# Another order of the last layer's seven products and of its loads, in a macaron block with Strassen-Winograd products

### Which function is being tuned?

```python
def ffn(x):                       # weights are +1 or -1, from bool arrays k0, k1, k2
    h = concat([x, -x], -1)
    h = relu(s0 * (h @ w(k0))) * 2      # 2048 -> 4096
    h = relu(s1 * (h @ w(k1))) * 2      # 4096 -> 4096
    return s2 * (h @ w(k2))             # 4096 -> 1024   (L2)
x = x + 0.5 * ffn(layernorm(x))
x = x + causal_linear_attn(layernorm(x), Wq, Wk, Wv, Wo, bo)
x = x + 0.5 * ffn(layernorm(x))
```

### What does the change do?

In hp 1 to 3 the order of L2 becomes P1, P2, P4, P6, P7, P5, P3. P4 is third, in banks of its own (3, 4, 5, 7), and P6 and P7 use the banks of P1 and P2. The 28 pieces of `hid` are requested one or two at a time after named steps of L1 and of L2, in the order A11, A12, A22, A21. The residual pages are requested from the end of P2 on. In hp 1 and hp 2 the pages of the norms, and the attention's weights in hp 1, wait for other events, in part for S3 instead of S4. In hp 0 the first four weight chunks of L2 are loaded in the order 1, 2, 3, 0, and the wait for `f_op` stands before two chunks only. VectorE's sums follow the new order.

```diff
+L2N_P = ("P1", "P2", "P4", "P6", "P7", "P5", "P3")
+L2N_V = (3, 4, 5, 7)
+L2N_BANK = (L2_X, L2_X, L2N_V, L2_X, L2_X, L2_Z, L2_Z)
+HID_AT = {1: ("A6", "B0", "B1", "P3b", "P3b", "B2", "B3", "P4a", "P4a", "B5", "P4b",
+              "B6", "B6", "B6")}
+HID_AT[2] = HID_AT[3] = ("A6", "B0", "B1", "C1", "B2", "B3", "C3", "B4", "B5", "C5", "P4b",
+                         "C6", "C6", "C6")
...
             def load_chunk(hp, r):
...
-                if hp == 0:
+                if hp == 0 and r in (N1, N1 + 7):
                     e.wait_ge(f_op, 4 * NP_)
...
-                    for q in range(4):
+                    for q in (1, 2, 3, 0) if r == N1 and hp == 0 else range(4):
                         load_chunk(hp, r + q)
...
             def load_pg2(m):
-                e.wait_ge(mmp, p2(2, *((2, 0), (2, 2), (3, 0))[m]))
-                e.wait_ge(sdn, n_s(2, "S4"))
+                e.wait_ge(mmp, p2(2, 1, 3))
+                e.wait_ge(sdn, n_s(2, "S4" if m == 2 else "S3"))
...
-            def load_hid(hp, q, g0, g1, name):
-                e.wait_ge(mmp, m1(hp, NP_ - 1, name))
-                e.wait_ge(hst_st[q], 16 * 7 * hp)
-                for g in range(g0, g1, 2):
+            def load_hid(hp, k0, k1):
+                for k in range(k0, k1):
+                    q, g = (A11, A12, A22, A21)[k // 7], k % 7 * 2
+                    if k < len(HID_AT[hp]):
+                        e.wait_ge(mmp, m1(hp, NP_ - 1, HID_AT[hp][k]))
+                    elif (k - len(HID_AT[hp])) % 2 == 0:
+                        e.wait_ge(mmp, p2(hp, 0, (k - len(HID_AT[hp])) // 2))
+                    if g == 0:
+                        e.wait_ge(hst_st[q], 16 * 7 * hp)
                     e.dma_start(out=hidn[q][:, g:g + 2, :],
...
             def load_xh(hp, t):
-                    e.wait_ge(mmp, p2(hp, t // 4, t % 4))
+                    e.wait_ge(mmp, p2(hp, 1, (3, 3, 4, 5, 5, 6, 7, 7)[t]))
...
             def l2(hp):                              # TensorE
+                        elif j == 0 and p == "P4" and hp >= 1:
+                            e.wait_ge(m1a, n_m1a(hp, NP_ - 1, "r22"))
+                            e.wait_ge(hid_in[A22], 112 * hp)
-                        if hp >= 1 and p == "P1":
+                        if hp >= 1 and p in ("P1", "P4"):
                             wait_last_read(e, hp, b)
-                        elif hp >= 1 and p == "P6" and j < 3:
-                            wait_last_read(e, hp, b)
+                        elif hp >= 1 and p == "P6":
+                            e.wait_ge(l2d, n_l2d(hp, f"c11{j}"))
+                        elif hp >= 1 and p == "P5":
+                            e.wait_ge(l2d, n_l2d(hp, "c210" if j == 3 else f"u3{j + 1}"))
...
+            def l2_new(hp):                          # VectorE
...
+                s_of(hp, "S1")
+                s_of(hp, "S2")
+                for j in range(4):
+                    e.wait_ge(mmp, p2(hp, 1, j))
+                    e.wait_ge(xh_in[j], 16 * (hp + 1))
+                    stt(c11[j], X[j], c11[j]).then_inc(l2d, 1)
+                    if j == 1:
+                        s_of(hp, "S3")
+                s_of(hp, "S4")
+                for j in range(4):
+                    e.wait_ge(mmp, p2(hp, 3, j))
+                    e.wait_ge(l2a, n_l2a(hp, j))
+                    e.wait_ge(l2d, n_l2d(hp, f"g12{j - 1}" if j else "c113"))
+                    stt(u, X[j], e1x[j]).then_inc(l2d, 1)
+                    e.wait_ge(l2d, n_l2d(hp, f"u2{j}"))
+                    add(c12[j], u).then_inc(l2d, 1)
+                for j in range(4):
+                    e.wait_ge(mmp, p2(hp, 2, j))
+                    e.wait_ge(xh_in[4 + j], 16 * (hp + 1))
+                    stt(c21[j], V[j], c21[j]).then_inc(l2d, 1)
...
```

More of the change, by code:

```diff
@@ L373, in build_program @@
     hst_st = [S(f"hst_st{q}") for q in range(4)]
-    hid_in = [S("hid_in0"), S("hid_in1")] + 2 * [S("hid_in23")]
+    hid_in = [S(f"hid_in{q}") for q in range(4)]
     b_in = [S(f"b_in{k}") for k in range(3)]
@@ L419, in build_program @@
         + [w + str(j) for w in ("c21", "c22", "c12") for j in range(4)])}
+    L2ND = {n: k + 1 for k, n in enumerate(
+        [f"c11{j}" for j in range(4)] + [w + str(j) for j in range(4) for w in ("u2", "g12")]
+        + [f"c21{j}" for j in range(4)]
+        + [w + str(j) for j in range(4) for w in ("u3", "g22", "g21")]
+        + [w + str(j) for w in ("c22", "c12") for j in range(4)])}
     def n_l1a(hp, g, what):
@@ L528, in n_l2d @@
     def n_l2d(hp, what):
-        return 36 * hp + L2D[what]
+        return 36 * hp + (L2ND if hp >= 1 else L2D)[what]
     def n_l2a(hp, j):
@@ L721, in load_chunk @@
                     i, q = (r - l1_chunks(hp)) // 4, (r - l1_chunks(hp)) % 4
+                    i = L2_P.index(L2N_P[i]) if hp >= 1 else i
                     e.dma_start(out=wl2[:, w, :, :], in_=k2c_d[i][:, q * 2048:(q + 1) * 2048]
@@ L971, in load_xa @@
                     e.wait_ge(mmp, p2(1, 1, 3))
-                    e.wait_ge(sdn, n_s(1, "S4"))
                     wait_l1_end(e, 1, "d")
@@ L1001, in l2 @@
                         load_xa(t)
+                    e.wait_ge(sdn, n_s(1, "S3"))
                     load_w(wk, 1, wko_in)
-                    e.wait_ge(mmp, p2(1, 2, 3))
+                    e.wait_ge(sdn, n_s(1, "S4"))
                     load_w(wv, 2, wv_in)
@@ L1087, in _ @@
                         else:
-                            load_hid(hp, A11, 0, 8, "A6")
-                            load_hid(hp, A11, 8, 14, "B1")
+                            load_hid(hp, 0, 3)
                         if hp == 1:
@@ L1098, in _ @@
                         else:
[L1099 to L1106, removed]
+                            load_hid(hp, 3, 28)
                 l2(hp)
@@ L1134, in transposes2 @@
                 if k == 3:
-                    wait_last_read(e, 2, 7)
+                    e.wait_ge(l2d, n_l2d(2, "c213"))
                 e.wait_ge(tr_evac, 8 + k - 3)
@@ L1185, in l0 @@
                                 e.wait_ge(l2d, n_l2d(hp - 1, f"c12{L2_Z.index(b)}" if b in L2_Z
-                                                     else f"c21{L2_Y.index(b)}"))
+                                                     else f"c21{L2N_V.index(b)}"
+                                                     if b in L2N_V else "u30"))
                             lo, hi = (256 * half, 256 * half + 256) if hp == 0 and step == 2                                 else (0, 512)
@@ L1399, in l2 @@
                 order = [*range(SPILL, NG), *range(SPILL)] if hp == 0 else [*range(NG)]
-                for i, p in enumerate(L2_P):
+                for i, p in enumerate(L2N_P if hp >= 1 else L2_P):
                     for j in range(4):
-                        b = L2_BANK[i][j]
+                        b = (L2N_BANK if hp >= 1 else L2_BANK)[i][j]
                         if j == 0 and p in s_of:
@@ L1442, in l2 @@
                                 e.wait_ge(refilled, 16 * SPILL)
-                            m = e.matmul(bank[b],
+                            m = e.matmul(banks8[b],
                                          a_of[p][:, pos2(hp, g), j * 128:(j + 1) * 128],
                                          wl2[:, slot(hp, r), g % 4, :],
-                                         start=(i in (0, 2, 5) and k == 0),
+                                         start=(i in ((0, 2, 3, 5) if hp >= 1 else (0, 2, 5))
+                                                and k == 0),
                                          stop=(k == NG - 1), skip_group_check=True)
@@ L2422, in s_of @@
                     else:
-                        e.wait_ge(hid_in[A21], 224 * hp)
+                        e.wait_ge(hid_in[A21], 112 * hp)
+                        e.wait_ge(hid_in[A22], 112 * hp)
                     e.tensor_tensor(out=S_OF["S1"], in0=a[A21], in1=a[A22], op=ALU.add
@@ L2434, in s_of, with stt, add @@
                 e.tensor_tensor(out=S_OF[what], in0=x, in1=y, op=ALU.subtract).then_inc(sdn, 1)
+            def l2_new(hp):
+                sc = deriv[:, 2:3]
+                def stt(out, x, y):
+                    return e.scalar_tensor_tensor(out=out, in0=x, scalar=sc, in1=y,
+                                                  op0=ALU.mult, op1=ALU.add)
+                def add(cols, x):
+                    return e.tensor_tensor(out=cols, in0=cols, in1=x, op=ALU.add)
+                c11, c12 = ([xh[:, XS[t], n:n + 512] for t in range(4)] for n in (0, 512))
+                c21, c22 = ([xh[:, XS[t], n:n + 512] for t in range(4, 8)] for n in (0, 512))
+                e1x = [tl2[:, k, :] for k in E1_OF]
+                X, V, Z = ([banks8[k] for k in ks] for ks in (L2_X, L2N_V, L2_Z))
+                u = tl2[:, U3, :]
+                s_of(hp, "S1")
[18 more added lines that the diff above has]
+                    stt(c21[j], V[j], c21[j]).then_inc(l2d, 1)
+                if hp == 1:
+                    a_stats(0, 0)
+                    a_stats(0, 1)
```

(36 more changed lines are left out.)

### What did one profiled run look like?

The page is one execution under the profiler, slowest core; times in us unless marked ns, Lnnn a source line. Parts: engine busy times, 40 slices in busy tenths (PEclk is TensorE's granted clock), DMA queues, the critical chain, the costliest instruction groups (busy, mean ns, idle before and its releaser), DMA issues.

```text
span 2599.7 us, 44069 instructions; the slowest of 8 cores (2575.8 to 2599.7 us)
## 1 busy us (share of the span) xinstructions
PE 2559.3 (98%) x15593; PEld 1465.5 (56%) x15626; DVE 1541.7 (59%) x1899; ACT 716.2 (28%) x1145; POOL 296.0 (11%) x525
## 2 busy tenths in 40 slices
PE   9999999999999999989999999999999999999999
PEld 4444444444456667634444447777754447777754
DVE  8677767587897777565887434343437344333453
ACT  4544444302411111203555331111110331111110
POOL 0022222200001111301000000000020000000020
PEclk9999999999999999999999999999999999999999
DMA  8586657678336665874543304454576304545583
GB/s 222 151 231 193 188 160 205 170 214 221 75 120 192 183 192 182 233 257 122 130 97 84 98 25 120 140 156 152 152 245 220 110 21 141 155 149 155 153 268 114
DMA packets 237764, 415.82 MB, mean 160 GB/s; under 512 B 74480, under 2 KB 121584, under 8 KB 237040
## 3 DMA queue, kind: packets, MB, share of 16 engines
q1 hardware_dynamic: 185712, 225.27, 31.3%
q0 software_dynamic: 50544, 183.54, 22.5%
q10 hardware_dynamic: 1296, 4.20, 0.4%
HBM read 297.83 MB, written 118.49 MB: 160 GB/s over the span
## 4 chain that ended last, share of the span: by engine, by line
PE 88%; DVE 4%; DMA 4%; issue 2%; ACT 1%; DVEq 0%; POOL 0%; SPq 0%; ACTq 0%; POOLq 0%
PE ps L1349 21%; PE ps L1309 14%; PE ps L1443 14%; PE ps L1279 13%; PE ps L1189 12%; PE ps L1475 7%; PE ps L1378 4%; PE ps L1242 3%; DMA wl<-k2c_scr 2%; DMA hid<-hid_scr 1%; DVE wl L2133 0%; PE ps L1469 0%; DVE ex L2161 0%; PE ps L1490 0%; PE ps L1508 0%
## 5 line engine op out<-in xcount | busy, mean ns | idle before, releaser
L1309 PE MATMUL ps<-act,wl 128*128 128x512 f16 x1792 | 403.4, 379 | 1.0 <-ACT act L1646 1.0
L1279 PE MATMUL ps<-act,wl 128*128 128x512 f16 x1792 | 387.5, 379 | 2.4 <-DVE tmp L2234 1.3
L1349 PE MATMUL ps<-act,wl 128*128 128x256 f16 x3072 | 361.8, 273 | 0.4 <-DMA wl<-k1c_scr 0.4
L1349 PEld LDWEIGHTS ps<-act,wl 128*128 128x128 fp8e4 x3072 | 300.5, 98 | 57.2 <-issue 0.7
L1279 PEld LDWEIGHTS ps<-act,wl 128*128 128x128 fp8e4 x1792 | 175.1, 98 | 214.7 <-issue 4.2
L1309 PEld LDWEIGHTS ps<-act,wl 128*128 128x128 fp8e4 x1792 | 175.2, 98 | 191.7 <-issue 1.5
L1349 PE MATMUL ps<-ex,wl 128*128 128x256 f16 x2304 | 276.6, 274 | 5.0 <-DVE wl L2133 2.3
L1443 PE MATMUL ps<-wl,act 128*128 128x512 fp8e4 x1152 | 257.8, 385 | 12.6 <-DVE act L2434 7.5
L1349 PEld LDWEIGHTS ps<-ex,wl 128*128 128x128 fp8e4 x2304 | 225.9, 98 | 32.7 <-issue 6.0
L1189 PE MATMUL ps<-xnf,d0v 128*128 128x512 f16 x1024 | 221.7, 379 | 0.0
L1443 PEld LDWEIGHTS ps<-wl,act 128*128 128x128 f16 x1152 | 113.2, 99 | 153.4 <-issue 24.2
(11 more groups left out here) (211 smaller groups left out, 3034.7 us busy)
## 6 DMA issues: line engine op xcount, KB each, us to landing
wl<-k1c_scr SPq DMA_DIRECT2D x272, 256.0 KB, 3.4
wl<-k1e_scr SPq DMA_DIRECT2D x128, 256.0 KB, 3.1
k1c_scr<-wl POOLq DMA_DIRECT2D x112, 256.0 KB, 3.1
wl<-k2c_scr SPq DMA_DIRECT2D x112, 256.0 KB, 7.4
hid_scr<-hst POOLq DMA_DIRECT2D x84, 256.0 KB, 3.3
stg<-k SPq DMA_DIRECT2D x64, 256.0 KB, 6.4
piece<-k1c_scr SPq DMA_DIRECT2D x32, 512.0 KB, 5.6
k1e_scr<-wl POOLq DMA_DIRECT2D x64, 256.0 KB, 3.3
```

The costliest lines, as they stand in the source:

```text
L1279: m = e.matmul(bank[b], wl1[:, slot(hp, r), c, :], act[:, L1_B[p], c, :], start=(i < 3 and c == 0), stop=(c == 15), skip_group_check=True)
L1309: m = e.matmul(out, wl1[:, slot(hp, r), c, :], act[:, L1_B[p], c, :], start=(c == 0), stop=(c == 15), skip_group_check=True)
L1349: m = e.matmul(out[:, side * 256:side * 256 + 256], wl1[:, slot(hp, r), 8 * side + c, :], src[:, c, :], start=(s < 3 and side == 0 and c = ...
```

### What were the times without the change?

| what | value |
|---|---|
| time, median of three executions | 2750.84 us (2602.6, 2750.84, 2913.65) |
| profiled execution, its own time | 2601.25 us |
| profiled execution, span of the slowest core | 2599.7 us |
| spans of the eight cores | 2575.8 to 2599.7 us |
| PE busy | 2559.3 us (98%) |
| PE weight loads busy | 1465.5 us (56%) |
| VectorE, ScalarE, GpSimd busy | 1541.7, 716.2, 296.0 us |
| DMA | 415.82 MB, mean 160 GB/s |
| chain that ended last | PE 88%, DVE 4%, DMA 4%, issue 2% |

### Faster or slower?

Change in run time: -0.47%.

The changed kernel takes 2589.1 us (median of six executions, 2587.46 lowest), the kernel before 2599.25 us at its lowest and 2601.25 us in its profiled execution. The ratio is 0.9953, 95% interval [0.9937, 0.9969]: about 12 us less. In some executions of either kernel the cores of one die run at a lower clock (up to 2914 us), which also lifts the median of 2750.84 us before; the ratio leaves them out.

What follows compares the result with a forecast made beforehand. The prediction took the kernel as bound by TensorE, busy 98% of the span, with only idle time and lowered clock to win: 7.5 + 3 + 3 + 1 = 14.5 us, less 1.5, so 13 us, from 2602 to 2589 us, range 2578 to 2608.

Steps and rivals of the forecast that it cites:

- The 7.5 us wait would go with P4 third: L2 of the second half pass: TensorE's wait for S2 before P6 goes wholly once P4 is third, 7.5 us.
- 1 us of slack: Second half pass: S2 done at about 1130 us, P6 starting at about 1131 us.
- 3 us of clock would come back with it: Behind the S2 wait in the second half pass: clock of 0.96 over 75 us, another 3 us won back.
- 1.5 us taken off for new waits: Deduction from the 14.5 us for new short waits: P6's slack against S2 is small and residual pages come later.
- Paced loads would take 3 us at the starts of the last two L2s: TensorE idles 3.4 and 3.1 us there at DMA shares of 0.97 and 0.98; paced page loads win some 3 us.
- 10.5 of 14.5 us: Gain before the deduction: 7.5 us wait and 3 us clock, within 7.5 + 3 + 3 + 1 = 14.5 us.
- 1 us from the first L2's chunks: First L2: the new order of its weight chunks wins some 1 us of chunk waits.
- The rival, stalls of 8 us in each of three L2s for late residual pages, 2611 us: Pages land after 1131 us, delaying sum c11 that frees P6's bank; three L2s stall some 8 us each; about 2611 us.

### Why the total was right and its parts were wrong

The forecast was 2589 us, 13 us under 2602; the changed kernel took 2589.1 us, a ratio of 0.9953 [0.9937, 0.9969]. The parts do not add up as they were forecast.

**Main cause.** TensorE had been starved by bursts of transfers around the starts of three L2s, on the slower core of each pair. The kernel before asked for 4 MB of residual pages right behind the last of 7 MB of hid pieces; the last of hid landed 26 us into L2 of the second half pass, S1 and S2 took 4.43 us each, and the third product, P6, waited 6.9 to 8.1 us on four cores, with a clock of 0.81 over the next 14.9 us on core 2. The change spreads the requests and puts P4, which needs no sum, where the wait had been. On these four cores L2 of the second half pass fell from 107.6 to 101.4 us and the last L2 from 100.9 to 96.9 us, together 10.3 of the 10.5 us by which their spans fell. It needs both. With the old requests for hid put back and P4 third, no core waited for S2 and yet the ratio was 1.0006, all of the gain gone: chunk waits of 12.9 us on the slowest core, the last L2 at 98 to 100 us instead of 96.9; of the order's own gain in the second half pass 1.9 us was there (L2 101.4 us after 103.3, mean of eight cores), and the third lost 3.6 (104.9 after 101.3). With the new requests and P6 third, the ratio was 1.0110: waits of 10 to 12 us for S2 in three L2s. Late residual pages alone in the kernel before gave 1.0011.

**The 7.5 us wait would go with P4 third: right.** S2 is ready 2.6 us before P6 begins, where 1 us of slack had been forecast, and no core waits.

**3 us of clock would come back with it: right for the old wait.** Behind it the clock had been 0.81 over 14.9 us, which is 2.8 us, and all of that came back.

**1.5 us taken off for new waits: far too little, and this is the step that failed.** On core 2 the new waits are 2.9 us in the second half pass and 1.7 us in the third, and 1.8 us of clock went with the first: 6.4 us. In the second half pass P5 waits 1.0 to 2.9 us for a weight chunk on all eight cores. L2 there went from 107.8 to 101.6 us on core 2, 6.2 us and not 10.5, and on two of the four faster cores it became 3 to 4 us longer. The three requests for the attention's wk, wv and wq (2 MB each) now stand within 11 us, right ahead of P5: the one for wq, tied to the end of the fourth product, moved up by 10 us on the late cores as the wait before it went, and on the faster cores those for wk and wv, now tied to S3 and S4, moved back by 5 to 8 us with these sums. The later residual pages are not the reason: with them back at the old steps P5 still waited 1.2 to 3.6 us. With wv and wq asked for later, this L2 took 96.9 us on every core and had no wait.

**Paced loads would take 3 us at the starts of the last two L2s: mis-sized and ascribed wrongly.** In the last L2 core 2 gained 4.0 us (100.9 to 96.9), 2.0 of it idle time and the rest clock, which the sum had left out here. In the one before it the gain was given back: chunk waits of 0.4 to 2.9 us a core went, but for 1.0 us on core 2, and three waits of 0.4, 0.6 and 0.7 us came for VectorE, which must read P7's banks (`u3`) before P5 may use them and now makes the norm's statistics in between. In the last L2, with the same banks and no norm, there are none. The mean of eight cores in the third half pass is 101.5 us after 101.3. And the sum gave the order 10.5 of 14.5 us and the pacing 3, as if they could be had apart; with the pacing of hid undone, nothing of the 12 us was left.

**1 us from the first L2's chunks: not shown.** Core 2 lost its wait there (98.7 to 97.1 us), but the mean of eight cores is 98.1 us after 98.3, and cores 0 and 4 wait 3.3 and 2.1 us for a chunk in the changed kernel. Over all runs this L2 has means of 97.7 to 99.4 us in the six kernels with the new chunk order and 98.3 and 97.9 us in the two with the old one.

**That the total fits is luck.** On core 2 the 13.4 us are 6.2 in L2 of the second half pass, 0.7 and 4.0 in those of the third and the last, 1.6 in the first, which did not show on the mean of eight cores, and 1.0 in the rest of the kernel, for which nothing had been forecast. The new waits were underrated by 4.9 us. Before their cost, the starts of the last two L2s gave 3.4 us more than the 3 us forecast, and the first L2, the second half pass and the rest of the kernel 2.0 us more together.

**The rival, stalls of 8 us in each of three L2s for late residual pages, 2611 us: did not come.** VectorE never waits for a residual page in the second half pass of the changed kernel: the pages land 7.1 us after their issue instead of 19.1, and with P4 third their sums are needed only a product later. With P6 third and the same late pages the stalls were there, 10 to 12 us in each of three L2s, though for S2, and 2628 to 2631 us.

The DMA side of this agrees with the Trainium skill, DMA: Bandwidth & Descriptors, section Issuing engines are not separate DMA queues: transfers asked for by different engines run on the same DMA engines and interleave. Here GpSimd's requests for wv and wq held up SyncE's 256 KB chunks, which took 12.3 us to land from 1145 to 1170 us in the changed kernel and 4.2 us in the kernel before; with both requests moved, the wait was gone.

### What carries over to other kernels?

Where a burst of loads stands before a product that needs sums of them, look for a product that needs none and put it there, and spread the requests by the same edit: either alone gave nothing or lost. Then follow every request that hangs on an event that the edit moves, also one that the edit leaves alone; here 6 MB of weights, tied to the end of a product and to sums, came together ahead of a chunk that had been in time. On a chip with all cores busy read each core's waits and not those of one, as the metric is that of the unluckiest.

### What did the runs show that was not expected?

The cores come in pairs, and one of each pair is late: by 5 to 27 us in 26 executions of the kernel before, by 3 to 11 us in five of the changed one. Which one it is changes from one execution to the next. The Trainium skill, HBM Reference, section Specifications (TRN2), says that the two cores of a pair share a domain's bandwidth, about 358 GB/s for each with both streaming. The rates in the bursts here, 317 and 318 GB/s over 25 us at DMA shares of 0.97 and 0.98, are 11% under that figure, and the bursts are where the late core lost its time; that the sharing makes one core late was not tried.

Behind a wait of 2.67 us the granted clock fell, to 0.87 over the 13.4 us that hold it (1161.6 to 1175.0 us, core 2). It does not always: at the same place on core 0 a wait of 2.88 us left it at 1.00, while one of 2.38 us on core 5 cost 1.8 us of clock. Three waits of 0.35 to 0.73 us within 9 us left it at 1.00 in the third half pass.
